# Other stage tables, edge counts without a branch, and 204-column pieces in a graph, attention and expert kernel

**Profiler page.** One profiled execution on the slowest core, in us unless ns is written; L12 is line 12 of the kernel. 1 busy time (PEld: TensorE's weight loads), 2 busy tenths in 40 slices (PEclk: granted clock), 3 DMA queues, 4 the chain that ended last, 5 costly groups with the idle time before them and its releaser, 6 DMA issues.

```text
span 873.5 us, 21657 instructions
## 1 busy us (share of the span) xinstructions
PE 734.3 (84%) x8818; PEld 596.5 (68%) x8818; DVE 571.2 (65%) x905; ACT 456.0 (52%) x794; POOL 411.6 (47%) x312
## 2 busy tenths in 40 slices
PE   2398674799999989998899699999999878967894
PEld 1397564687778767877688577877778656755683
DVE  3605436737785779566965578577957895678544
ACT  0133432556655567554855475556655654535572
POOL 1100212335664565556554745455645655465565
PEclk9788795899999999998999899999999998979997
DMA  6644352477338763776178634774322233231640
GB/s 81 84 77 90 36 56 20 111 113 111 93 94 110 96 128 85 122 102 140 35 142 96 102 93 117 97 114 118 93 81 79 69 89 92 68 88 37 173 144 22
DMA packets 65683, 80.75 MB, mean 92 GB/s; under 512 B 26130, under 2 KB 49066, under 8 KB 65578
## 3 DMA queue, kind: packets, MB, share of 16 engines
q1 hardware_dynamic: 62562, 76.69, 46.4%
q10 hardware_dynamic: 3016, 2.57, 1.9%
HBM read 75.06 MB, written 4.18 MB: 91 GB/s over the span
## 4 chain that ended last, share of the span: by engine, by line
PE 46%; DVE 22%; issue 10%; DMA 7%; POOL 7%; ACT 6%; SPq 0%; ACTq 0%; POOLq 0%; DVEq 0%
PE expert_ps L741 12%; PE expert_ps L770 11%; PE front L515 4%; POOL st L1275 4%; DVE shared L1224 4%; DVE shared L1103 3%; PE front L638 3%; DMA xt<-in_x 3%; DMA shared<-gates_d 3%; ACT px L814 2%; PE expert_ps L783 2%; POOL shared L1294 2%; PE front L671 2%; PE front L683 2%; PE front L659 2%
## 5 line engine op out<-in xcount | busy, mean ns | idle before, releaser
L1294 POOL TENSOR_TENSOR shared<-shared 128x408 f32<-128x408 f32 x224 | 263.3, 1176 | 246.9 <-DVE shared L1224 237.1
L889 ACT ACTIVATE shared<-expert_ps,b1s 128x408 f32<-128x408 f32 x512 | 286.2, 599 | 150.8 <-PE expert_ps L741 147.3
L741 PE MATMUL expert_ps<-shared 128*64 128x408 f16 x2048 | 246.2, 348 | 17.5 <-issue 9.1
L770 PEld LDWEIGHTS expert_ps<-shared,w2s 128*64 128x64 f32 x4096 | 213.1, 141 | 36.7 <-DVE shared L1224 13.6
L770 PE MATMUL expert_ps<-shared,w2s 128*64 128x102 f32 x4096 | 232.5, 257 | 6.4 <-DVE shared L1224 4.8
L1224 DVE SCALAR_TENSOR_TENSOR shared<-expert_ps,b2p,shared 128x408 f32<-128x408 f32 x256 | 160.1, 637 | 89.2 <-PE expert_ps L770 49.6
L741 PEld LDWEIGHTS expert_ps<-shared 128*64 128x64 f16 x2048 | 93.7, 110 | 76.9 <-ACT shared L889 37.7
L1275 POOL TENSOR_TENSOR st<-st,mhalf 102x16 f32<-102x16 f32 x24 | 77.1, 3212 | 102.1 <-DVE st L1060 102.1
L638 PE MATMUL front<-adj,shared 112*128 112x168 f32 (+2 forms) x384 | 59.1, 311 | 17.5 <-ACT shared L841 15.6
L638 PEld LDWEIGHTS front<-adj,shared 112*128 112x128 f32 x384 | 55.4, 202 | 24.1 <-issue 23.3
L1103 DVE TENSOR_TENSOR shared<-shared,st 102x1024 f32<-102x1024 f32 x24 | 51.3, 2136 | 19.9 <-POOL st L1275 19.9
(11 more groups left out here) (186 smaller groups left out, 842.6 us busy)
## 6 DMA issues: line engine op xcount, KB each, us to landing
shared<-gates_d SPq DMA_DIRECT2D x256, 204.0 KB, 4.2
xt<-in_x SPq DMA_DIRECT2D x47, 196.0 KB
xt<-in_x SPq DMA_DIRECT2D x36, 192.5 KB
out<-alone SPq DMA_DIRECT2D x16, 204.0 KB
xt<-in_x ACTq DMA_DIRECT2D x12, 192.5 KB
gates_d<-shared SPq DMA_DIRECT2D x8, 102.0 KB, 2.3
shared<-in_L_ffn_w SPq DMA_DIRECT2D x1, 512.0 KB
w2s<-in_L_ffn_w SPq DMA_DIRECT2D x1, 512.0 KB
```

What stands on the lines that cost most here:

```text
L741: m = mm(Z[r, n % 2, 0:GROUP], w1s[:, part, e, r], x2T[:, par, g // 2, GROUP * (g % 2):GROUP * (g % 2 + 1)], start=(part == 0), stop=(part ...
L770: m = mm(O[D * e:D * (e + 1), turn % 2, TOK * c:TOK * (c + 1)], w2s[:, 2 * ep + e, :], hid[:, (n - 1 + e) % 4, TOK * c:TOK * (c + 1)], sta ...
L889: act.activation(hid[:, n % 4, :], Z[:, n % 2, 0:GROUP], ACT.Relu, bias=b1s[:, n % EXPERTS:n % EXPERTS + 1]).then_inc(sems["hidden"], 1)
L1294: tt(acc[:, g % 2], acc[:, g % 2], tmp[:, (7 * g + ep) % TMPS], ALU.add).then_inc(sems["added"], 1)
```

**Old kernel.**

| | before |
|---|---|
| time, median of 3 (lowest to highest) | 872.72 us (871.06 to 875.77) |
| the profiled execution: its time, its span | 875.29 us, 873.5 us |
| TensorE (PE) busy | 734.3 us, 84% |
| VectorE (DVE) busy | 571.2 us, 65% |
| ScalarE (ACT) busy | 456.0 us, 52% |
| GpSimd (POOL) busy | 411.6 us, 47% |
| mean granted TensorE clock | 0.936 of full speed |
| first layernorm square (L851) on the chain starts at | 96.07 us |
| one copy of expert weights (L831) on the chain | 1.76 us |
| first expert activation (L889) starts at | 160.4 us |
| last expert activation starts at | 857.4 us |

**Computes.**

```python
def reference(x, txt, ...):
    h = tok(x, W_embed, b_embed, W_gcn, b_gcn, W_out, b_out, edge_index)   # 784 nodes of 64 per image
    h = jnp.concatenate([h, txt], axis=1)                                  # 816 tokens
    h = h + attn(_layernorm(h), Wqkv, Wout, bout, gamma, beta)
    h = h + ffn(_layernorm(h), gate_w, gate_b, w1, b1, w2, b2, gamma, beta)
    return h

def tok(...):
    h = patches(x) @ W_embed + b_embed + sin_positional_encoding
    deg = zeros(N).at[dst].add(1.0) + 1.0
    for i in range(3):
        hw = h @ W_gcn[i]
        agg = hw / deg + scatter_add(dst, hw[src] * deg[src] ** -0.5 * deg[dst] ** -0.5)
        h = relu(agg + b_gcn[i])
    return h @ W_out + b_out

def attn(x, ...):                       # 8 heads of 8
    q, k, v = split(x @ Wqkv)
    k = softmax(k, over tokens); q = q * 64 ** -0.5
    out = (v @ (k^T q per head)) @ Wout + bout
    return layernorm(out) * gamma + beta

def ffn(x, ...):                        # 16 experts, 64 -> 128 -> 64, the two best gates
    topk_w = softmax(top_k(x @ gate_w + gate_b, 2))
    expert_out = relu(x @ w1[e] + b1[e]) @ w2[e] + b2[e]
    y = x + sum over the two chosen of topk_w * expert_out
    return (y - mean) / sqrt(var + eps) * gamma + beta
```

**Modification.** The stage tables of the full passes get other step numbers, and the first two passes and the last ones get tables of their own; a step number of 64 or more, or below 0, means the pass behind or ahead. TensorE counts the near edges without a branch ahead of it, embeds the first pair, and only then reads the flag for far edges, which are counted again under the branch if there are any. The position table is loaded once instead of twice, from ScalarE's queue. The expert biases get a semaphore of their own, so that the waits for the expert weights stand later. Adding the last shift (`f_beta`) moves from the attention table to that of the closing layernorm. The second expert matmul works on two pieces of 204 columns instead of four of 102.

```diff
 GRAPH = (
-    ("embed", "pe", 0, 3), ("embed", "pe", 1, 3), ("node_copy", "dve", 0, 6), ("aggregate", "pe", 0, 13),
...
-    ("tokens", "pe", 0, 57), ("tokens_copy", "dve", 0, 61),
+    ("embed", "pe", 0, 0), ("embed", "pe", 1, 3), ("node_copy", "dve", 0, 9), ("aggregate", "pe", 0, 27),
...
+    ("tokens", "pe", 0, 63), ("tokens_copy", "dve", 0, 63),
 )
 ATTENTION = (
-    ("ln_sum", "dve", 0, 0), ("ln_sub", "dve", 0, 0), ("ln_square", "act", 0, 5), ("ln_var", "dve", 0, 0),
-    ("ln_rstd", "pool", 0, 1), ("ln_apply", "dve", 0, 4), ("x1_turn", "pe", 0, 8), ("x1_copy", "act", 0, 10),
...
-    ("hbeta", "pool", 0, 0), ("f_beta", "pool", 0, 35),
+    ("ln_sum", "dve", 0, 0), ("ln_sub", "dve", 0, 0), ("ln_square", "act", 0, 0), ("ln_var", "dve", 0, 0),
+    ("ln_rstd", "pool", 0, 1), ("ln_apply", "dve", 0, 1), ("x1_turn", "pe", 0, 3), ("x1_copy", "act", 0, 3),
...
+    ("hbeta", "pool", 0, 0),
 )
 FINAL_0 = (
...
+    ("f_beta", "pool", 0, 1), ("fold", "pe", 0, 18), ("f_add", "dve", 0, 19), ("fold", "pe", 1, 33),
...
 )
+FIRST_PIXELS = (
+    (("pixels", "act", 0, 49), ("pixels", "act", 1, 54), ("pixels", "act", 2, 58), ("pixels", "act", 3, 64),
+     ("pixels", "act", 4, 75), ("pixels", "act", 5, 76), ("pixels", "act", 6, 77), ("pixels", "act", 7, 77),),
...
+)
+FIRST_GRAPH = (
...
+LAST_GRAPH = (
...
+    ("tokens", "pe", 0, 60), ("tokens_copy", "dve", 0, 60),
+)
+LAST_ATTENTION = (
+    ("ln_sum", "dve", 0, -2), ("ln_sub", "dve", 0, -1), ("ln_square", "act", 0, 3), ("ln_var", "dve", 0, 0),
...
+LAST_FINAL_0 = (
...
+LAST_FINAL_1 = (
...
+FIRST_ATTENTION = (
+    ("ln_sum", "dve", 0, 9), ("ln_sub", "dve", 0, 25), ("ln_square", "act", 0, 3), ("ln_var", "dve", 0, 32),
...
 WEIGHTS = (
...
-     ("w1_back", "pe", 0, 50), ("w1_out", "act", 0, 52), ("w1_back", "pe", 1, 55), ("w1_out", "act", 1, 57),
...
+     ("w1_back", "pe", 0, 25), ("w1_out", "act", 0, 42), ("w1_back", "pe", 1, 44), ("w1_out", "act", 1, 45),
...
                 sp.dma_start(wg[r, :, r], W_gcn.rearrange("l k d -> k l d")).then_inc(s_wemb, 16)
-            sp.dma_start(pos[:], c_pos).then_inc(s_wemb, 16)
             for part in range(5):
                 load_image_part(sp, 0, part)
             for b in range(2):
@@ -400,10 +471,10 @@
             sp.dma_start(mask[:], c_mask).then_inc(s_w, 16)
             for d, s in ((btok, b_out), (batt, bout), (ga_b, ga), (ba_b, ba), (gf_b, gf), (bf_b, bf), (gateb, gate_b)):
                 row_bc(d, s, s.shape[0]).then_inc(s_w, 16)
+            sp.dma_start(b1n[:], b1).then_inc(s_wb, 16)
+            sp.dma_start(b2n[:], b2.rearrange("(u e) d -> u (e d)", e=2)).then_inc(s_wb, 16)
             sp.dma_start(w1n[:], w1.rearrange("e h f -> h e f")).then_inc(s_wx, 16)
-            sp.dma_start(b1n[:], b1).then_inc(s_wx, 16)
             sp.dma_start(w2s[:], w2.rearrange("e f h -> f e h")).then_inc(s_wx, 16)
-            sp.dma_start(b2n[:], b2.rearrange("(u e) d -> u (e d)", e=2)).then_inc(s_wx, 16)
...
                     if ffn is not None:
                         ffn_step(ffn, fpar, n)
+                    ending = ffn is not None and ahead is None
                     if tail:
-                        put(FINAL_1, final_step, n, ffn - 1, 1 - fpar)
+                        put(LAST_FINAL_1 if ending else FINAL_1, final_step, n, ffn - 1, 1 - fpar)
                     if ffn is not None:
-                        put(FINAL_0, final_step, n, ffn, fpar)
+                        put(LAST_FINAL_0 if ending else FINAL_0, final_step, n, ffn, fpar)
+                    if ffn == 0:
+                        put(FIRST_ATTENTION, front_step, n + STEPS, 0, 0)
                     if front is not None:
-                        put(ATTENTION, front_step, n, front, par)
-                    if ahead is not None:
-                        put(GRAPH[2:] if setup == 0 else GRAPH, front_step, n, ahead, par)
+                        put(FIRST_ATTENTION if setup is not None else LAST_ATTENTION if ending else ATTENTION,
+                            front_step, n, front, par)
+                    if setup == 1:
+                        put(FIRST_PIXELS[0], front_step, n + STEPS, ahead, par)
+                    if ahead == PAIRS - 1:
+                        put(LAST_ATTENTION, front_step, n - STEPS, ahead, ahead % 2)
+                        put(LAST_GRAPH, front_step, n, ahead, par)
+                    elif ahead is not None:
+                        put(GRAPH if setup is None else FIRST_GRAPH[setup], front_step, n, ahead, par)
                         if ahead + 1 < PAIRS:
-                            put(PIXELS, front_step, n, ahead + 1, par)
+                            put(PIXELS if setup is None else FIRST_PIXELS[setup], front_step, n, ahead + 1, par)
                     if setup is not None:
                         put(WEIGHTS[setup], setup_step, n, 0, 0)
 
@@ -495,7 +575,7 @@
             for p in range(2, PAIRS + 2):
                 body(p if p < PAIRS else None, p - 1 if p <= PAIRS else None, (p - 1) % 2, p - 2, p % 2, p > 2)
             for n in range(STEPS):
-                put(FINAL_1, final_step, n, PAIRS - 1, 1)
+                put(LAST_FINAL_1, final_step, n, PAIRS - 1, 1)
...
-            pe.wait_ge(s_far, 1)
-            far_pe = pe.value_load(far[0:1, 0:1], min_val=0, max_val=1)
 
             def spread_roots():
                 pe.wait_ge(s_ddiag, 1)
@@ -561,37 +637,36 @@
                        start=False, stop=False, skip_group_check=True)
                 return m
 
+            for j in range(EC):
+                if j == EC // 2:
+                    spread_roots()
+                pe.wait_ge(s_src, j + 1)
+                for t in range(NB - 1):
+                    m = count(near_count(t), t, j, *window(t), first=t % 3 == 0)
+            m.then_inc(s_cnt, NB - 1)
+            pe.wait_ge(s_posx, 2)
+            for j in range(EC):
+                m = count(near_count(NB - 1), NB - 1, j, *window(NB - 1))
+            m.then_inc(s_cnt, 1)
+
+            pe.wait_ge(s_fold, 2)
+            embed(0, 0)
+            embed(0, 1)
+
+            pe.wait_ge(s_far, 1)
+            far_pe = pe.value_load(far[0:1, 0:1], min_val=0, max_val=1)
             with pe.If(far_pe):
-                spread_roots()
-                pe.wait_ge(s_posx, 2)
-                pe.wait_ge(s_src, EC)
                 for q in range(2 * NB):
                     if q >= 4:
                         pe.wait_ge(s_adj, q - 3)
                     for j in range(EC):
                         m = count(T[0:TB, q % 4, 0:HALF], q // 2, j, HALF * (q % 2), HALF * (q % 2 + 1))
                     m.then_inc(s_cnt, 1)
-            with pe.Else():
-                for j in range(EC):
-                    if j == EC // 2:
-                        spread_roots()
-                    pe.wait_ge(s_src, j + 1)
-                    for t in range(NB - 1):
-                        m = count(near_count(t), t, j, *window(t), first=t % 3 == 0)
-                m.then_inc(s_cnt, NB - 1)
-                pe.wait_ge(s_posx, 2)
-                for j in range(EC):
-                    m = count(near_count(NB - 1), NB - 1, j, *window(NB - 1))
-                m.then_inc(s_cnt, 1)
-
-            pe.wait_ge(s_fold, 2)
-            embed(0, 0)
-            embed(0, 1)
 
             pe.wait_ge(s_posx, 2)
             pe.wait_ge(s_dinv, 2)
             pe.wait_ge(s_w, 16 * NW)
-            pe.wait_ge(s_wx, 16 * 4)
+            pe.wait_ge(s_wb, 16 * 2)
             tr(F[:, 2, 0:LAYERS], bg_rows[:].rearrange("l b d -> l (b d)"), ident[0:LAYERS, 0:LAYERS])
             tr(F[:, 2, 192:320], wv[:], ident[:])
             tr(F[:, 2, 320:336], b1n[:], ident[0:EXPERTS, 0:EXPERTS])
@@ -600,6 +675,7 @@
             def setup_step(what, idx, p, par):
                 if what == "w1_turn":
                     pe.wait_ge(s_adj, 2 * NB)
+                    pe.wait_ge(s_wx, 32)
...
                 elif what == "x1_turn":
                     after(pe, "normed", p, 1)
+                    after(pe, "gates_ready", p, 0)
...
-                for c in range(4):
+                for c in range(2):
+                    r = slice(2 * TOK * c, 2 * TOK * (c + 1))
                     for e in range(2):
-                        m = mm(O[D * e:D * (e + 1), turn % 2, TOK * c:TOK * (c + 1)], w2s[:, 2 * ep + e, :],
-                               hid[:, (n - 1 + e) % 4, TOK * c:TOK * (c + 1)], start=True, stop=True)
+                        m = mm(O[D * e:D * (e + 1), turn % 2, r], w2s[:, 2 * ep + e, :], hid[:, (n - 1 + e) % 4, r],
+                               start=True, stop=True)
                 m.then_inc(sems["outputs_ps"], 1)
...
+            act.dma_start(pos[:], c_pos).then_inc(s_wemb, 16)
+            act.wait_ge(s_const, 32)
             for part in range(5, 12):
                 load_image_part(act, 0, part)
             act.wait_ge(s_wemb, 16 * 9)
-            act.activation(pos, pos, ACT.Identity, bias=bemb[:]).then_inc(s_posb, 1)
```

(115 more changed lines are left out.)

29 lines of the change are left out of this document (10 added, 19 removed), and 4 rows, old and new, of the table WEIGHTS.

**Estimate beforehand.** It took in-order waiting to bound setup, TensorE (84.56 of 90 us busy) the middle passes, and the attention chain as much as TensorE the second-last; 14 + 2 + 3 + 6 = 25 us off 872.7 gives about 848 us, range 826 to 868.

**After the run.** Change in run time: +8.9%.

The changed kernel takes 950.51 us (median of 4, 944.47 to 958.15) against 872.97 us before; the ratio is 1.089, with a 95% interval of 1.0805 to 1.0975. The profiled execution took 944.47 us, its span is 942.7 us against 873.5 us before, 69.2 us more.

A forecast was written before the change was run, and what follows sets the result against it.

The forecast's parts named there:

- 3 us less over the six middle passes: Middle passes: new tables begin attention earlier but put the tokens in the last slot; 3 us less over six passes.
- The way to the other side: Middle passes: TensorE waits at slot 3 for the layernorm, about 5 us in each of six, about 878 us; slower 0.10.
- Setup: Before the first expert matmul: 14 us sooner, 8 us for the counts and 6 us for the order on ScalarE.
- Counting edges without the branch: Setup: edge counts start without the branch, which moves behind the embedding; 8 us sooner.
- the new order on ScalarE: Setup: four pixel copies go behind the first layernorm square, weight copies ahead of the image load's wait; 6 us sooner.
- The second matmul in 204-column pieces: Second expert matmul: weight loads halve, but already run under the matmuls and columns streamed stay; 2 us over 256 units.
- The last two passes: End of the kernel: 6 us less from the last passes' own tables.

**Why the prediction was wrong.**

**The main cause.** The change made the kernel 9% slower because new step numbers in the full passes put steps that have to wait ahead of expert work on engines that run in order. Outside those passes it is a gain: with the full passes' five tables as before and everything else changed the kernel took 855.2 us, by the ratio 2.5% less than before, against 950.5 us with the new tables. Of the 88.8 us that the six full passes lost, 45.0 us stand in steps 0 to 8 and 35.9 us in steps 32 to 40. The loss in steps 32 to 40 is one number: the closing layernorm's square on ScalarE went from step 53 to step 36, right behind the issue of a store for which the program has it wait. Put back alone it gave 43.3 us (950.5 to 907.2 us), and these steps then took 73.2 us in the six passes, against 110.1 us changed and 74.2 us before; moved alone in the kernel before it cost 62.7 us (872.7 to 935.4 us), with 60.4 us of waits for the store on ScalarE. The loss in steps 0 to 8 has several waits in it, of which one is shown by itself below.

**The step that failed: "3 us less over the six middle passes".** The prediction took the free TensorE time (84.56 of 90 us busy) as what the tables could gain, and priced what they could lose at nothing in the sum. Measured, these six passes went from 552.8 to 641.6 us, 88.8 us more. The busy share bounds only the gain. The loss has no such bound: a wait that ScalarE or TensorE meets ahead of ready work can come out as time almost whole. Moved alone in the kernel before, the square brought ScalarE 69.1 us more of waiting at that place (60.4 us for the store and 8.7 us for the sum that it squares) and the kernel 62.7 us more. And behind a long wait TensorE ran at half clock for a while (0.54 granted in the 10 us around the longest wait of pass 4). For the same work TensorE's busy time in pass 1 rose from 84.35 to 90.25 us, at a mean clock of 0.92 instead of 1.00.

**What was overlooked in the diff.** The prediction read the tables as a question of attention and tokens. It did not go through each moved step and ask what that step waits for. The square's wait for the earlier store stands in the function that the table calls, and the store is issued by a third engine, SyncE, in the middle of the pass. In pass 4 the stored data were ready at 615.5 us, the store was issued at 642.50 us, and the square started at 656.08 us, 13.6 us after the issue. In the profile before nothing waits for this store, since the square stood at step 53. But its time could be read there; in pass 4 it goes out at step 35, one step ahead of the square's new place:

```profile
585.59 0.49 SPq L418 DMA_DIRECT2D out<-alone  x1
```

**The way to the other side was named, but only half of it.** The prediction's counter-case was that TensorE waits for the layernorm at step 3 of each middle pass, about 5 us in six passes, for 878 us. The place was right: steps 0 to 8 of a full pass went from about 13 to 19.5 to 21.1 us, 45.0 us in the six passes instead of the 30 us of the counter-case. The store's wait was not in it. At the pass's start the reason was one of several. With graph, attention, pixels and the square as before, the fourth fold at step 3 instead of 4 alone made the difference between 896.6 and 853.2 us: it put a wait of 7.80 us for the first gating product, which VectorE runs right behind the layernorm's first operations, ahead of 6.4 us of embedding that needed no waiting. In the changed kernel the pixel copies at the last step, the layernorm's square at the first and the split embedding hold the same stretch, so that putting the fold back there gave nothing (911.7 against 907.2 us with the square alone).

**What stays open.** Between the kernel with the square alone put back (907.2 us) and the one with all five tables put back (855.2 us) lie some 50 to 60 us, which go with the other numbers of the five tables together; in the two traces 43.7 us of them stand in steps 0 to 8. The graph's table gave 12.6 us beside the square. Pixels or attention put back one at a time, or both, gave nothing while the fold stood at step 3, and with the fold behind the embedding they were not tried singly. So how these share the rest is not settled.

**Setup: right in sum.** Counting edges without the branch and the new order on ScalarE were put at 8 and 6 us, 14 us together. The first expert activation came at 148.7 instead of 160.4 us, 11.7 us sooner, the counts at 29.83 instead of 44.18 us, the first layernorm square at 82.44 instead of 96.07 us. No run tells the two terms apart.

**The second matmul in 204-column pieces: little, as predicted, but not measured alone.** It was put at 2 us in all. The loads of one second matmul fell from 0.84 to 0.66 us, but the matmuls only from 0.88 to 0.86 us; over the 256 times that it runs this is, as an estimate, some 5 us at most.

**The last two passes: near.** 6 us were predicted; they went from 91.8 and 52.4 to 88.7 and 47.7 us, 7.8 us less. No run tells their new tables from the wider pieces.

**What to carry to other kernels.**

In a program of in-order engines, a step's place is judged by what it waits for: list for every moved step the transfer, bank or result it needs and where that is issued, above all for waits on a store that frees a buffer. Free time on the busiest engine bounds what a new order can gain, not what it can lose. Where several waits hold one stretch, undoing one of them can give nothing until the last one is undone: here, with square and graph as before (894.6 us), the old pixel steps took 899.7 us, the old attention steps 893.5 us, both 896.6 us, and both with the fold put back as well 853.2 us. So put back groups and then single numbers, not only single numbers from the changed side.

**What the runs showed of the hardware.**

One moved instruction of 0.63 us on ScalarE, which is busy about half of the time, cost 62.7 us of 873 us. It brought ScalarE 69.1 us more of waiting there, so nearly all of the waiting came out as time. In the changed kernel's pass 4 one sees why: after the last expert activation at 646.14 us TensorE ran the products for the next two and then stood for 9.78 us.

The clock adds to such a wait. With graph, attention, pixels and square as before, the embedding behind a wait of 7.80 us took 8.14 us, at a granted clock of 0.77. With the fold also put back behind it, TensorE had not stood still, and the same embedding took 6.37 us.
